# Two 256-column blocks first, a round ahead of the last four units, and smaller last norm groups

### Which function is being tuned?

```python
e = concatenate([par_u0*par_u1*(diag_u*x_u @ W_u) + x_u, par_i0*par_i1*(diag_i*x_i @ W_i) + x_i])
h = adj @ (adj.T @ e)
x1 = layernorm(x + (h - mean(h)) * rsqrt(var(h) + 1e-5) * gamma + beta + x)
x2 = layernorm(x1 + second_layer(x1, adj))   # its thresholds leave no edge with these data:
            XX
```

### What does the change do?

The first 512 columns become two blocks of 256 (units of four tiles, ten to a block), whose six rounds are placed by hand among the units of the blocks behind. For all further blocks, TensorE takes 16 units of block c + 1, then the first round of block c, then the last four units, then the other two rounds; VectorE's queue is ordered to match, and banks are assigned anew. The block before the last has three rounds, as the others, where it had four. The last block's rounds and norm groups are 8, 8, 8, 8, 4 and 4 tiles, where they were five of 8. The mean and epsilon of the variances go into the squares' scale and an extra column of the sums, so that a group needs one VectorE instruction where it took two. The first four groups' outputs are made and stored by ScalarE, into four buffers where there were two.

```diff
-    WIDTHS = (512,) * 10
+    WIDTHS = (256, 256) + (512,) * 9
     NB = len(WIDTHS)
     COL_FIRST = [sum(WIDTHS[:c]) for c in range(NB)]
     SLOT = 1024
...
     UNITS = UNIT_FIRST[NB]
     SLOTS = 40
-    SLOT_FIRST = [20 if c % 2 == 0 else 0 for c in range(NB)]
+    SLOT_FIRST = [20, 30] + [0 if c % 2 == 0 else 20 for c in range(2, NB)]
     assert sum(WIDTHS) == N and max(WIDTHS) == CH
-    PARTS = [((0, 10), (10, 14), (24, 16))] * (NB - 2)
-    PARTS += [tuple((t, 10) for t in range(0, T, 10)), tuple((t, 8) for t in range(0, T, 8))]
+    PARTS = [((0, 8), (8, 16), (24, 16))] * 2 + [((0, 10), (10, 14), (24, 16))] * (NB - 3)
+    PARTS += [((0, 8), (8, 8), (16, 8), (24, 8), (32, 4), (36, 4))]
...
+    NORMS = len(PARTS[NB - 1])
+    BY_ACT = 4
...
+        def banks_of_block(c):
+            return c % 2 == 0
...
         def upper_banks(g):
             c = place_of_round(g)[0]
             if c == NB - 1:
-                return g > LAST
-            return c > 0 and (g - ROUNDS_AT[c]) % 2 == 1
+                return banks_of_block(NB - 2) == (g == LAST)
+            return banks_of_block(c) == (c < 2 or g < ROUNDS_AT[c + 1] - 1)
...
         def nat_of(k):
-            return pair[(0, 1, 0, 1, 2)[k]][:, :].rearrange("p (t d) -> p t d", d=2 * D)
+            first = 4 if upper_banks(LAST) else 0
+            b = first + 2 * (k % 2) if k < NORMS - 1 else 4 - first
+            return pair[b // 2][:, :].rearrange("p (t d) -> p t d", d=2 * D)
...
+            pool.wait_ge(round_done, ROUNDS_AT[NB - 2] + 2)
+            for k in range(2):
+                nc.gpsimd.memset(c_sq[k][:, :, D:D + 1], LN_EPS).then_inc(eps_put, 1)
+                nc.gpsimd.memset(y_sq[k][:, :, D:D + 1], LN_EPS * LN_EPS).then_inc(eps_put, 1)
+            for k in range(LGROUPS):
                 center_x(k)
+            pool.wait_ge(x_steps, 1 + 3 * LGROUPS)
             root_c(0)
-            pool.wait_ge(rstd_made, 1)
-            center_x(LGROUPS - 1)
-            pool.wait_ge(x_steps, 1 + 3 * LGROUPS)
             root_c(1)
             root_y(0)
             root_c(2)
             root_y(1)
             root_c(3)
+            root_y(2)
             root_c(4)
-            root_y(2)
+            root_c(5)
             root_y(3)
             root_y(4)
+            root_y(5)
...
             def square_c(k):
                 act.wait_ge(nat_made, k + 1)
-                nc.scalar.activation(c_sq[k % 2][:, :, :], nat_of(k)[:, :, 0:D],
-                                     ACT.Square).then_inc(c_squared, 1)
+                if k >= 2:
+                    act.wait_ge(var_made, k - 1)
+                nc.scalar.activation(c_sq[k % 2][:, 0:norm_size(k), 0:D], nat_of(k)[:, 0:norm_size(k), 0:D],
+                                     ACT.Square, scale=D ** -0.5).then_inc(c_squared, 1)
             def square_y(k):
                 act.wait_ge(y_made, k + 1)
-                nc.scalar.activation(y_sq[k % 2][:, :, :], x_all[:, group_tiles(k), :],
-                                     ACT.Square).then_inc(y_squared, 1)
+                if k >= 2:
+                    act.wait_ge(y_var_made, k - 1)
+                nc.scalar.activation(y_sq[k % 2][:, 0:norm_size(k), 0:D], x_all[:, norm_tiles(k), :],
+                                     ACT.Square, scale=((1.0 + LN_EPS) / D) ** 0.5).then_inc(y_squared, 1)
+            def make_out(k):
+                act.wait_ge(scale_made, k + 1)
+                for i in range(norm_size(k)):
+                    t = norm_tiles(k).start + i
+                    made = nc.scalar.activation(ln_o[k % 4][:, i, :], x_all[:, t, :], ACT.Copy, scale=scale[:, t:t + 1])
+                made.then_inc(out_made_act, 1)
+                act.wait_ge(out_made_act, k + 1)
+                store_out(act, k)
             square_c(0)
             square_c(1)
             square_y(0)
-            act.wait_ge(c_summed, 1)
             square_c(2)
             square_y(1)
-            act.wait_ge(c_summed, 2)
+            make_out(0)
             square_c(3)
-            act.wait_ge(y_summed, 1)
             square_y(2)
-            act.wait_ge(c_summed, 3)
+            make_out(1)
             square_c(4)
-            act.wait_ge(y_summed, 2)
+            square_c(5)
             square_y(3)
-            act.wait_ge(y_summed, 3)
+            make_out(2)
             square_y(4)
+            square_y(5)
+            make_out(3)
...
-            for v in range(3):
-                turn_unit(v)
+            turn_unit(0)
             make_e(3)
-            for v in range(3, 7):
-                turn_unit(v)
+            turn_unit(1)
             make_e(4)
-            for v in range(7, UPB[0] - 2):
+            for v in range(2, 6):
                 turn_unit(v)
             turn_half(0)
-            for v in range(UPB[0] - 2, UPB[0]):
+            for v in range(6, 9):
                 turn_unit(v)
-            for g in rounds_of(0):
-                for v in units_of(1, *place_of_round(g)[1:]):
-                    turn_unit(v)
-                if g == ROUNDS_AT[1] - 1:
-                    turn_half(1)
-                add_round(g)
-                if g == 0:
-                    make_gamma_and_beta()
-            for c in range(1, NB - 1):
+            add_round(0)
+            for v in range(9, 12):
+                turn_unit(v)
+            add_round(1)
+            for v in range(12, 14):
+                turn_unit(v)
+            add_round(2)
+            make_gamma_and_beta()
+            for v in range(14, 16):
+                turn_unit(v)
+            turn_half(1)
+            for v in range(16, 24):
+                turn_unit(v)
+            add_round(3)
+            for v in range(24, 32):
+                turn_unit(v)
+            add_round(4)
+            for v in range(32, 37):
+                turn_unit(v)
+            add_round(5)
+            for v in range(37, 39):
+                turn_unit(v)
+            turn_half(2)
+            turn_unit(39)
+            for c in range(2, NB - 1):
                 first = UNIT_FIRST[c + 1]
                 for v in range(first, first + 13):
                     turn_unit(v)
+                add_round(ROUNDS_AT[c])
+                turn_unit(first + 13)
                 turn_half(c + 1)
-                for v in range(first + 13, first + 15):
-                    turn_unit(v)
-                add_round(ROUNDS_AT[c])
-                if c < NB - 2:
-                    for v in range(first + 15, UNIT_FIRST[c + 2]):
+                if c == NB - 2:
+                    for v in range(first + 14, first + 16):
+                        turn_unit(v)
+                    dve.wait_ge(x_again, 16 * 2)
+                    nc.vector.tensor_reduce(x_sum[:, :], x_all[:, :, :], X, ALU.add).then_inc(x_summed, 1)
+                    add_round(ROUNDS_AT[c] + 1)
+                    for v in range(first + 16, UNITS):
+                        turn_unit(v)
+                else:
+                    for v in range(first + 14, first + 19):
                         turn_unit(v)
                     add_round(ROUNDS_AT[c] + 1)
-                    add_round(ROUNDS_AT[c] + 2)
-                else:
-                    for v in range(first + 15, first + 17):
-                        turn_unit(v)
-                    add_round(ROUNDS_AT[c] + 1)
-                    dve.wait_ge(x_again, 16 * 2)
-                    nc.vector.tensor_reduce(x_sum[:, :], x_all[:, :, :], X, ALU.add).then_inc(x_summed, 1)
-                    add_round(ROUNDS_AT[c] + 2)
-                    for v in range(first + 17, UNITS):
-                        turn_unit(v)
-                    add_round(ROUNDS_AT[c] + 3)
+                    turn_unit(first + 19)
+                add_round(ROUNDS_AT[c] + 2)
...
             def sum_c(k):
                 dve.wait_ge(c_squared, k + 1)
-                tiles = group_tiles(k)
-                nc.vector.tensor_reduce(c_sum[:, tiles], c_sq[k % 2][:, :, :], X, ALU.add).then_inc(c_summed, 1)
-                dve.wait_ge(c_summed, k + 1)
-                nc.vector.tensor_scalar(var[:, tiles], c_sum[:, tiles], 1.0 / D, LN_EPS,
-                                        ALU.mult, ALU.add).then_inc(var_made, 1)
...
             sum_c(0)
             add_round(LAST + 2)
             make_y(0)
...
             sum_y(0)
             add_round(LAST + 3)
             make_y(1)
-            make_out(0)
             sum_c(2)
             sum_y(1)
             add_round(LAST + 4)
             make_y(2)
             sum_c(3)
             sum_y(2)
+            add_round(LAST + 5)
+            make_y(3)
             sum_c(4)
-            make_out(1)
-            make_y(3)
-            make_y(4)
-            sum_y(3)
-            make_out(2)
-            sum_y(4)
-            make_out(3)
+            sum_c(5)
             dve.wait_ge(max_found, 2)
-            nc.vector.tensor_reduce(all_max[0:1, :], bank[6][0:1, 0:P], X, ALU.max).then_inc(max_found, 1)
```

(177 more changed lines are left out.)

23 lines of the change are left out of this document (10 added, 13 removed).

### Where does the old version spend its time?

How to read it: one execution, slowest core, us unless ns; L and a number is a source line. 1 busy time by engine, 2 the same in 40 slices (tenths; PEclk the granted TensorE clock), 3 DMA queues, 4 the chain that set the end, 5 groups by cost and what they waited for, 6 DMA issues and landing times.

```text
span 412.5 us, 13885 instructions
## 1 busy us (share of the span) xinstructions
PE 383.8 (93%) x6018; PEld 223.2 (54%) x6018; DVE 324.7 (79%) x404; ACT 266.6 (65%) x497; POOL 68.6 (17%) x122
## 2 busy tenths in 40 slices
PE   8987999999999999999999999999999999999940
PEld 7543555565464455546445554644555464668740
DVE  3699769799695979769786966988696697694783
ACT  3696938799888488578848857884785688100220
POOL 2001100303003000300200030011003001169663
PEclk9999999999999999999999999999999999999995
DMA  8999999954992998399389929957992995400002
GB/s 293 386 387 381 386 386 387 382 217 144 388 386 109 322 387 314 114 388 385 138 289 379 354 83 373 387 184 260 385 370 55 392 386 202 130 4 3 29 27 82
DMA packets 56706, 109.87 MB, mean 266 GB/s; under 512 B 3776, under 2 KB 3904, under 8 KB 56640
## 3 DMA queue, kind: packets, MB, share of 16 engines
q1 hardware_dynamic: 56352, 108.84, 72.6%
q10 hardware_dynamic: 288, 0.09, 0.1%
HBM read 107.60 MB, written 1.31 MB: 264 GB/s over the span
## 4 chain that ended last, share of the span: by engine, by line
PE 51%; DMA 23%; SPq 18%; DVE 2%; issue 2%; POOL 1%; ACT 0%; DVEq 0%; ACTq 0%
PE pair L1382 39%; DMA pooled<-in_adj 22%; SPq L977 17%; PE pair L1363 10%; PE pair L1395 2%; DMA pooled<-in_x 2%; POOL pooled L1052 1%; DVE pooled L1204 1%; SPq L968 1%; DVE pooled L1182 1%; SPq L963 1%; POOL pooled L1047 0%; DVE pooled L1272 0%; DVE pooled L1264 0%; DVE pooled L1293 0%
## 5 line engine op out<-in xcount | busy, mean ns | idle before, releaser
L1086 ACT ACTIVATE scratch<-pooled 128x1024 bf16<-128x1024 f32 x200 | 210.5, 1053 | 63.8 <-DMA pooled<-in_adj 61.9
L1182 DVE STREAM_TRANSPOSE pooled<-pooled 128x1024 f32<-128x1024 f32 x200 | 228.8, 1208 | 11.3 <-ACT scratch L1086 8.9
L1363 PE MATMUL pair<-pooled,rows_in 128*64 128x256 f32 x1600 | 186.0, 383 | 10.7 <-DMA pooled<-in_adj 10.3
L1382 PE MATMUL pair<-pooled,col_sum 32*64 32x320 f32 (+3 forms) x4224 | 177.4, 485 | 0.9 <-DVE pooled L1204 0.5
L1363 PEld LDWEIGHTS pair<-pooled,rows_in 128*64 128x64 f32 x1600 | 109.6, 137 | 88.4 <-DMA pooled<-in_adj 31.1
L1382 PEld LDWEIGHTS pair<-pooled,col_sum 32*64 32x64 f32 x4224 | 94.0, 132 | 78.7 <-issue 57.0
L1204 DVE TENSOR_TENSOR pooled<-pooled,pair 128x320 f32<-128x320 f32 (+3 forms) x120 | 58.1, 545 | 44.6 <-PE pair L1382 44.6
L1022 POOL COPY col_sum<-col_half 32x256 f32<-32x256 f32 x80 | 31.6, 394 | 317.6 <-DVE col_half L1191 314.6
L1095 ACT COPY col_sum<-col_half 32x256 f32<-32x256 f32 x80 | 32.2, 403 | 11.1 <-DVE col_half L1191 10.3
L1086 ACT ACTIVATION_READ_ACCUMULATOR scratch<-pooled 128x1 f32 x200 | 37.4, 187 | 0.0
L1113 ACT ACTIVATE pooled<-pair 128x512 f32<-128x512 f32 x5 | 3.0, 598 | 39.3 <-PE pair L1395 39.3
(11 more groups left out here) (47 smaller groups left out, 62.2 us busy)
## 6 DMA issues: line engine op xcount, KB each, us to landing
pooled<-in_adj SPq DMA_DIRECT2D x200, 512.0 KB, 10.1
pooled<-in_x SPq DMA_DIRECT2D x5, 256.0 KB, 3.7
out<-pooled SPq DMA_DIRECT2D x5, 256.0 KB, 2.0
pooled<-in_x SPq DMA_DIRECT2D x1, 768.0 KB, 6.9
pooled<-in_x SPq DMA_DIRECT2D x1, 512.0 KB, 3.7
pooled<-in_w_ui ACTq DMA_DIRECT2D x1, 64.0 KB, 2.9
beta_sb<-in_beta SPq DMA_DIRECT2D x1, 32.0 KB, 9.0
pooled<-in_scales ACTq DMA_DIRECT2D x1, 22.0 KB, 3.2
```

The costliest lines, as they stand in the source:

```text
L1086: nc.scalar.activation(scratch[v % 2][:, :], slots[slot_of(v)], ACT.Square, accum_out=square_sum[:, v:v + 1]).then_inc(unit_scanned, 1)
L1182: nc.vector.transpose(tiles, tiles).then_inc(unit_turned, 1)
L1363: mm = pe.matmul(block_bank[c % 2][half(h), 0:w // 2], rows_in[:, t, :], slots[slot_of(v)][:, at:at + w // 2], start=(t == 0), stop=(t == ...
L1382: mm = pe.matmul(round_banks(g)[a][half(b % 2), 0:w].rearrange("p (t r) -> p t r", r=32), col_sum[c % 2][quadrant(a), b, :], to[quadrant(a ...
```

### How fast was the old version?

| | |
|---|---|
| median of 3 runs | 415.44 us (413.74 to 416.66) |
| the profiled execution's own time | 414.27 us |
| its span in the profile | 412.5 us |
| TensorE busy, share of the span | 383.8 us, 93% |
| VectorE busy | 324.7 us, 79% |
| ScalarE busy | 266.6 us, 65% |
| GpSimd busy | 68.6 us, 17% |
| read from HBM | 107.60 MB |

### Did it help?

The kernel now needs 2.9% less time.

The changed kernel takes 403.12 us (median; 401.39 to 405.61) beside 415.85 us (413.74 to 416.66) for the kernel before, measured together: a ratio of 0.971 (95% interval 0.964 to 0.977), 2.9% faster. The profiled execution took 403.13 us, its span is 401.1 us against 412.5 us: 11.4 us to find.

What follows compares the result with a forecast made beforehand. TensorE was taken to bound the kernel almost everywhere. From 415.4 us: 12 off for holes, 1.5 back for switches and vector order, 1 off at the start, 2.5 off at the end, 401.4; predicted 401 us, range 396 to 408.

Steps and rivals of the forecast that it cites:

- The largest term: Middle: a first round ahead of a block's last four units fills the holes waiting for loads, 12 us gained.
- the start: Blocks of 256 columns let rounds start near 33 us: 3.8 us gained, less 2.5 us for narrow units, net 1 us.
- The strongest rival: Vector engine holds TensorE to a 36.8 us period, narrow blocks slow the start by 3 us: about 421 us; slower 0.03.
- The price of narrow units: At the start, twice the matmuls and weight loads; the second narrow block may lose 2.5 us.
- The end: Behind the last product, 15.9 us before: half-sized groups shorten most steps, 2.5 us off by estimate.
- The doubt in the forecast: Behind the last product: half-sized groups shorten each step except perhaps the GpSimd powers and the store; no separate size.

### Why was the prediction right, and where it missed?

The time, 403.1 us, lies in the range of 396 to 408 us, 2 us above the 401 us that were forecast. The largest term was right. That the total came so close is in part luck: the start was off by 5.5 us (1 us of gain forecast, 4.5 us of loss measured), and 3.5 us of gain near the end that were not forecast made up for much of it.

**The main cause of the gain is the new order, and it was predicted by mechanism and by size.** The forecast's thought was that a block's last unit, multiplied 18.8 us after the round that freed its slot, would no longer be waited for with a round moved ahead of the last four units. The forecast was 12 us for the filled holes less 1.5 us for more switches and a tighter vector queue, 10.5 us. Measured from the end of the rounds of the first 1024 columns to the point where all units are multiplied and only the last two blocks' rounds are left, the middle of the kernel went from 239.0 to 229.1 us, 9.9 us, and the period of a block from 36.45 to 35.13 us, against 34.88 us of plain work. With the old order put back (with its banks, its vector queue and its four rounds in the block before the last) the kernel took 412.1 us instead of 403.1, and this middle 237.7 us. The order and its banks were not tried apart. The strongest rival, that the vector engine's queue would hold TensorE up, did not come about: that engine is busy for 29.44 of 35.13 us, and in the middle TensorE waits for nothing.

The Trainium skill, Perfetto Trace Analysis, Optimization Strategy, says that a gap that repeats on the engine that should be saturated can mean too little room for the next tile. The trace agrees: the hole came once in 36.45 us, behind loads into slots that had come free too late.

**The step that failed is the start.** It was put so: "the rounds could start near 33 us, with eight more units (7 us) still to do: 3.8 us gained", less 2.5 us for the narrow units, and net a gain of 1 us in the sum. The first round did start early, at 27.6 us. But the rounds of the first 1024 columns were done at 114.3 us, not at 109.8: 4.5 us lost. What failed is the thought that TensorE, once started early, would go on without a pause. An extra block means one more set of adds over all 40 tiles, 6.3 us of the vector engine's time, which is busy for 36.56 us of the 37 from 44 to 81 us, and TensorE waited for its copies and adds into the sums five times, 6.4 us in all. With three quarters of the second block's adds left out the kernel took 400.15 us, 3.0 us less. And behind that stood a second limit: wide units came in every 1.35 us there (the DMA moved 387 GB/s), and with the adds gone TensorE caught up with them between 85 and 90 us. Work that is begun sooner on data that come at a fixed rate brings the next wait forward.

The forecast also gave the new order no price at the start, and it has one. The rounds of the first 1024 columns were done at 109.8 us before, and at 114.3 us with new order and narrow blocks. They were done at 113.2 us with the old order and narrow blocks, and at 113.6 us with the new order and blocks of 512, where TensorE waited 2.74 us for a bank that the next block's units need. Either part alone loses most of what the two lose together:

```profile
0.00:113.20 113.20, 104.36 (x1522) 69.68 (x1524) 94.08 (x119) 84.22 (x170) 13.46 (x48) 1.00 0.95 332
0.00:113.60 113.60, 104.28 (x1362) 59.71 (x1362) 87.90 (x106) 83.74 (x163) 12.00 (x40) 1.00 0.91 328
```

The first line is of the old order with narrow blocks; the second is of the new order with blocks of 512.

**The price of narrow units was real but small.** Seven of them in a row took 8.04 us, 1.15 each, against 0.87 for a wide one; that is 2.8 us for ten, and 2.5 us were forecast. The Trainium skill, TensorE: Matmul & The Clock Gate, LDWEIGHTS (loading the stationary operand), has the load of weights scale with their columns alone, about 53 ns for 64 columns, so that halving the moving columns leaves it whole. The trace agrees in kind: a load of 64 columns takes 137 ns on average, for narrow and wide units alike, and a narrow unit has twice as many. The size differs, 137 ns and not 53, and the measurement decides. The loads from memory that bring narrow units in were slower too: 351 GB/s between 8 and 27 us against 389 before, with rows of 1 KB where they were 2 KB. The Trainium skill, DMA: Bandwidth & Descriptors, Why small descriptors are slow (HBM only), has a fixed cost for every packet. That agrees in kind: the profile counts 14416 packets under 2 KB, where it counted 3904 before.

```profile
8.00:27.00 19.00, 17.44 (x268) 15.32 (x268) 16.75 (x25) 14.52 (x31) 1.96 (x7) 1.00 1.10 351
```

That line is of the changed kernel; this one of the kernel before:

```profile
8.00:27.00 19.00, 17.88 (x177) 11.51 (x176) 15.36 (x23) 14.30 (x28) 0.00 (x0) 1.00 1.05 389
```

With ten blocks of 512 and all else changed the time was 404.1 us beside 403.1 us: with the new order, the narrow start brings and costs nothing that these runs can tell.

**The end was under-sized.** Forecast 2.5 us; behind the last product 4.2 us were saved, 15.9 to 11.7. With groups of eight put back that stretch took 15.4 us and the kernel 407.6 us, so 3.7 us of it are the small groups. They cost 0.9 us of it again ahead of the last product, where TensorE has one more round to do (46.0 us for the last rounds, and 45.1 us with groups of eight): 2.8 us net. The doubt in the forecast was whether GpSimd's powers shrink with the group. They do: eight columns take 1.64 us, and two groups of four columns 1.98 us together (timeline of the changed kernel).

```profile
388.30 1.64 POOL L1083 TENSOR_TENSOR pooled<-pooled,minus_half 128x8 f32<-128x8 f32 x1
...
390.20 1.98 POOL L1078 TENSOR_TENSOR pooled<-pooled,minus_half 128x4 f32<-128x4 f32 x2 [0.26 <-DVE pooled L1325]
```

Another 1.8 us, in the last rounds (47.8 to 46.0 us), were not forecast at all. Half of it, 0.9 us, is idle time that is gone: TensorE was busy for 46.88 of the 47.8 us before, and for all 46.0 after. The other half is busy time. A round of eight tiles there took 3.95 to 4.06 us on the chain before and 3.64 us after, and about as much with groups of eight or with the old order put back; which part of the change did that was not tried and stays open.

### What carries over to other kernels?

Where a loop has the same small hole in every turn, ask when the late load is wanted, not only when it is issued: moving work that is ready ahead of the last few loads filled a hole of 1.3 us in each turn. It was not free: the banks that it needs can make the first blocks wait. A start that begins its second stage earlier gains only if the supply and every helper engine have room for the rest; count their work up to the point where both versions have done the same. And cut the last groups small: the stretch behind the last product is a chain of short steps, and it shrank by a quarter, for 0.9 us more of TensorE's work ahead of it.

### What did the runs show of the hardware?

- TensorE's granted clock fell after waits of 2 to 4 us, in some executions and not in others with the same wait. In the changed kernel TensorE waited 2.30 us at 67 us and the clock stayed at 1.00. In the kernel with groups of eight it waited 2.31 us at the same place, and the next 5.4 us show 0.69 (the line below), a mix of the two levels of 1.2 and 2.4 GHz: a round of 3.69 us took 5.26 us. With blocks of 512 it fell after 2.74 us of waiting (sixteen units took 15.7 us and not 14.0), but not after the same wait in the kernel that has groups of eight as well (14.0 us). With the old order and a stall near the end it fell after 4.10 us of waiting, and the next two rounds took 2.8 us more. So such a wait cost up to 1.7 times its length. That this makes part of the spread between executions is likely, and not shown: each kernel has one trace.

```profile
69.60:75.00 5.40, 5.33 (x66) 1.94 (x68) 4.45 (x4) 1.73 (x4) 0.00 (x0) 0.69 1.05 386
```

- A power of GpSimd over 128 partitions takes 1.64 us for eight columns and 0.99 us for four.
